# Cross attention: the last two weighted sums back to back, the projection of the token part behind them

**Profiler page.** One profiled execution on the slowest core, in us unless ns is written; L12 is line 12 of the kernel. 1 busy time (PEld: TensorE's weight loads), 2 busy tenths in 40 slices (PEclk: granted clock), 3 DMA queues, 4 the chain that ended last, 5 costly groups with the idle time before them and its releaser, 6 DMA issues. The chain is left out here.

```text
span 1949.9 us, 28689 instructions
## 1 busy us (share of the span) xinstructions
PE 1608.5 (82%) x8600; PEld 1352.9 (69%) x8600; DVE 1270.7 (65%) x1879; ACT 903.3 (46%) x1313; POOL 485.8 (25%) x473
## 2 busy tenths in 40 slices
PE   4899899989999939797888879776699999999800
PEld 3777777777777727665766667565599999999700
DVE  6888888888888735651842743543677777777655
ACT  5665666655666524411512422420366666666500
POOL 1121111121111111104204203203233333333276
PEclk8999999999999969688789779878799999999955
DMA  7756666656666439600000000000587777777787
GB/s 249 243 200 204 224 230 227 213 190 219 227 226 215 155 120 355 249 12 11 11 32 22 11 32 22 6 17 25 197 295 282 282 279 289 278 284 278 260 269 248
DMA packets 106483, 350.26 MB, mean 180 GB/s; under 512 B 20688, under 2 KB 21584, under 8 KB 99152
## 3 DMA queue, kind: packets, MB, share of 16 engines
q1 hardware_dynamic: 90960, 305.75, 44.5%
q0 software_dynamic: 15488, 44.09, 7.0%
HBM read 282.52 MB, written 67.27 MB: 179 GB/s over the span
## 5 line engine op out<-in xcount | busy, mean ns | idle before, releaser
L490 DVE TENSOR_TENSOR xa_ctx_lo<-xa_raw,xa_ctx_hi 128x1024 fp32r<-128x1024 f32 x256 | 321.0, 1280 | 50.4 <-ACT xa_ctx_hi L359 47.7
L359 ACT ACTIVATE xa_ctx_hi<-xa_raw 128x1024 fp32r<-128x1024 f32 x256 | 264.8, 1056 | 118.2 <-PE xa_summed L84 54.6
L1712 POOL DMA_INDIRECT ex_xg<-normed_rows,ex_pair_token x104 | 158.7, 1526 | 322.4 <-issue 233.6
L82 PE MATMUL ex_up<-ex_xT_hi,ex_w_hi 128*128 128x256 f32 x784 | 224.5, 286 | 1.6 <-issue 1.6
L1830 DVE TENSOR_TENSOR ex_w_lo<-ex_w_raw,ex_w_hi 128x2048 fp32r<-128x2048 f32 x99 | 174.7, 1764 | 77.7 <-ACT ex_w_hi L1731 76.6
L83 PE MATMUL ex_up<-ex_xT_lo,ex_w_hi 128*128 128x256 f32 x784 | 219.9, 281 | 0.0
L84 PE MATMUL ex_up<-ex_xT_hi,ex_w_lo 128*128 128x256 f32 x784 | 219.6, 280 | 0.0
L82 PEld LDWEIGHTS ex_up<-ex_xT_hi,ex_w_hi 128*128 128x128 f32 x784 | 148.6, 190 | 1.8 <-issue 1.8
L1731 ACT ACTIVATE ex_w_hi<-ex_w_raw 128x2048 fp32r<-128x2048 f32 x99 | 148.5, 1501 | 0.8 <-issue 0.5
L83 PEld LDWEIGHTS ex_up<-ex_xT_lo,ex_w_hi 128*128 128x128 f32 x784 | 148.7, 190 | 0.0
L84 PEld LDWEIGHTS ex_up<-ex_xT_hi,ex_w_lo 128*128 128x128 f32 x784 | 148.4, 189 | 0.0
(11 more groups left out here) (265 smaller groups left out, 4007.1 us busy)
## 6 DMA issues: line engine op xcount, KB each, us to landing
ex_w_raw<-W_expert SPq DMA_DIRECT2D x51, 1536.0 KB, 6.4
xa_raw<-ctx_cols SPq DMA_DIRECT2D x128, 512.0 KB, 4.7
xa_raw<-ctx_rows SPq DMA_DIRECT2D x128, 512.0 KB, 4.5
y_rows<-sa_acc SPq DMA_DIRECT2D x6, 4096.0 KB, 29.0
y_rows<-ex_y SPq DMA_DIRECT2D x48, 512.0 KB, 3.2
xa_x_in<-x SPq DMA_DIRECT2D x16, 256.0 KB, 5.1
xa_raw<-W_lT SPq DMA_DIRECT2D x8, 512.0 KB, 5.0
x_rows<-xa_x SPq DMA_DIRECT2D x16, 256.0 KB, 3.7
```

What stands on the lines that cost most here:

```text
L82: nc.tensor.matmul(out, sh, mh, start=first, stop=False)
L359: return nc.scalar.activation(out, src, ACT.Copy)
L490: return V.tensor_tensor(out, raw, hi.bitcast(F32), ALU.subtract)
L1712: pool.indirect_dma_start(xg[:, u, t, :], None, normed, bass.IndirectOffsetOnAxis(ap=pair_token[:, u, t:t + 1], axis=0))\
```

**Starting point.**

| what | value |
|---|---|
| time, median of 3 | 1946.87 us |
| the profiled execution: its own time, and its span | 1951.77 us, 1949.9 us |
| PE busy, share of the span | 1608.5 us, 82% |
| DVE busy | 1270.7 us, 65% |
| ACT busy | 903.3 us, 46% |
| GpSimd busy | 485.8 us, 25% |
| cross attention, 330 to 373 us: PE, DVE, ACT, GpSimd busy of 43 | 40.35, 36.19, 26.96, 6.64 us |
| granted TensorE clock there | 1.00 |

**Reference program.**

```python
cq = jnp.einsum('bcd,bqd,d->bcq', c, q, w_cq) + b_cq
s = (c @ w_c + b_c)[:, :, None] + (q @ w_q + b_q)[:, None, :] + cq
a = jax.nn.softmax(s, axis=2)
c2q_att = jnp.einsum('bcq,bqd->bcd', a, q)            # the weighted sum, over 2048 context rows
b_att = jax.nn.softmax(jnp.max(s, axis=2), axis=1)
q2c_att = jnp.einsum('bc,bcd->bd', b_att, c)[:, None, :]
x = jnp.concatenate([c, c2q_att, c * c2q_att, c * q2c_att], axis=-1)   # the last is the token part
z = x @ W_l.T + b_l
```

**Patch.** The same operations, in another order on every engine. On PE, the turning of the last group of probabilities moves up from behind `gather(b, 2)` to behind `gather(b, 1)`, and `project(3, ...)`, the projection of the token part, moves from before `gather(b, 3)` to behind it. ACT, DVE and GpSimd are reordered along with it; `token_part` on DVE is split in two, and its second half comes after the norm of the next batch.

```diff
 GpSimd, step
                 token_maximum(b)
+                if more:
+                    inverse_spread(b + 1)
+                hold(b)
                 x_plus_bias(b, r, i)
-                hold(b)
-                if more:
-                    inverse_spread(b + 1)
                 token_part_low(b)
 ScalarE, step
                 probsT_high(b, 2)
+                if more:
+                    cols_high(b + 1, 2)
+                probsT_high(b, 3)
                 token_part_high(b)
                 if more:
-                    cols_high(b + 1, 2)
                     normed_turned(b + 1)
+                    normed_high(b + 1)
                     cols_high(b + 1, 3)
-                    normed_high(b + 1)
                     normed_weighted_high(b + 1)
-                probsT_high(b, 3)
-                if more:
                     cols_high(b + 1, 4)
 VectorE, step (token_mean is the first half of the old token_part)
                 if more:
                     norm_moments(b + 1, 1 - r, i + r)
+                token_mean(b)
+                probsT_low(b, 2)
+                if more:
+                    norm(b + 1, 1 - r)
                 token_part(b)
-                if more:
-                    norm(b + 1, 1 - r)
-                probsT_low(b, 2)
+                probsT_low(b, 3)
                 if more:
                     cols_low(b + 1, 0)
                     cols_low(b + 1, 1)
+                    normed_weighted(b + 1)
                     cols_low(b + 1, 2)
-                    normed_weighted(b + 1)
-                    cols_low(b + 1, 3)
                     normed_weighted_low(b + 1)
-                probsT_low(b, 3)
-                if more:
-                    for u in range(4, NU):
+                    for u in range(3, NU):
                         cols_low(b + 1, u)
 TensorE, step
                 gather(b, 1)
+                turn_probs(b, 3)
                 if more:
                     turn_normed(b + 1)
                 gather(b, 2)
-                turn_probs(b, 3)
+                gather(b, 3)
                 pe.wait_ge(cq2c_lo_done.sem, cq2c_lo_done.value(b, 1))
                 project(3, cq2c_hi, cq2c_lo, False, False).then_inc(c_projected.sem, 1)
-                gather(b, 3)
```

More of the change, by code:

```diff
@@ L341, in step @@
                 token_maximum(b)
-                x_plus_bias(b, r, i)
-                hold(b)
                 if more:
                     inverse_spread(b + 1)
+                hold(b)
+                x_plus_bias(b, r, i)
                 token_part_low(b)
@@ L550, in sums, with token_mean @@
                 V.reciprocal(row_inv[:], row_sum[:]).then_inc(sum_steps.sem, 1)
-            def token_part(b):
+            def token_mean(b):
                 dve.wait_ge(q2c_summed.sem, q2c_summed.value(b, 1))
@@ L557, in token_part @@
                 V.tensor_scalar(q2c[:], q2c_ps, tok_inv[:], None, ALU.mult).then_inc(q2c_steps.sem, 1)
+            def token_part(b):
                 dve.wait_ge(q2c_steps.sem, q2c_steps.value(b, 2))
@@ L606, in step @@
                     norm_moments(b + 1, 1 - r, i + r)
-                token_part(b)
+                token_mean(b)
+                probsT_low(b, 2)
                 if more:
                     norm(b + 1, 1 - r)
-                probsT_low(b, 2)
+                token_part(b)
+                probsT_low(b, 3)
                 if more:
```

**Forecast.** TensorE was taken to set the pace in the cross attention, 40.56 us a batch; of 2.5 us of waits a batch (38 us, 1909 us), 1.8 us over 15 batches were counted, 27 us: 1920 us, range 1904 to 1939.

**Effect.** Run time stayed within half a per cent, up by 0.48%.

The changed kernel is slightly slower: 1959.08 us (median of 6, 1956.35 to 1962.43) against 1949.68 us of the kernel before in the same series, ratio 1.0048 with a 95% interval of 1.0027 to 1.0068. That is 9.4 us more, where 27 us less were forecast. (1949.68 us is the median of six executions; the 1946.87 us from which the forecast starts is that of three of them.)

The account below looks back on a forecast made before the run.

Parts of the forecast that it names:

- 27 us less were forecast: Whole kernel: 1.8 us a batch taken as gain over 15 batches, 27 us in all, giving 1920 us.
- TensorE's two waits for turned probabilities: Cross attention, before the third (1.18 us) and fourth (1.62 us) weighted sums: both waits go, 2.5 us a batch.
- these 28.3 us over 460 us: TensorE's waits for low parts of turned probabilities before the third and fourth weighted sums, 2.5 us in a batch.
- VectorE's column units slip: Next batch's column units start some 1.7 us later on VectorE, behind norm, token part and fourth low part.
- the reserve: First exponential ends at 337.46, TensorE asks at 339.42: 2.0 us can be gained before the exponentials hold TensorE.
- the chain that ends in the exponentials: VectorE's work stays the same, so this chain should leave a batch at about its old distance from the start.
- the 1.8 us a batch: Gain taken in the cross attention out of a possible 2.5 us a batch, 27 us in all.
- The token projection, now last: TensorE's projection of the token part, moved last in the batch: its low part is ready long before.
- The strongest way to the other side: Column units and weighted norm slip; TensorE waits before scores and turning, 3 us a batch, about 1955 us; slower 0.08.

**Why the prediction was wrong.**

The main cause of the outcome: the change takes away all of TensorE's waits before the weighted sums, but it puts VectorE's four weightings of the turned norm (`normed_weighted`) in front of its low part of column unit 2 and the low part of the weighted norm in front of unit 3 (a unit is an eighth of the context of the next batch). The context passes through a ring of four raw tiles, each loaded anew when VectorE has made its low part. The tiles of units 2 and 3 come free 1.9 to 2.4 us later, so units 6 and 7 and the row units behind them land later, and the low part of the turned weighted sum, which VectorE makes behind these, comes 1.42 us later while TensorE asks for it 3.1 us earlier. TensorE waits 2.1 us a batch for it. With nothing but units 2 and 3 put back in front, that wait fell from 20.1 to 0.4 us over ten batches and the kernel took 1950.9 us beside 1959.3 us of the kernel before, a ratio of 0.9957 where the full change has 1.0048; the low part came 0.8 us earlier, and TensorE, whose scores then start later, asked for it 1.2 us later. With only the loads of units 4 to 7 cut to a quarter, the wait fell to 5.7 us and the changed kernel by 1.2%, the kernel before by nothing (0.9996).

Point by point:

- That TensorE's two waits for turned probabilities go, worth 2.5 us a batch, was right. The page shows 5.8 us of idle time before the weighted sums instead of 42.0, and the scores end 3.1 us earlier in a batch. Beside these 28.3 us over 460 us the trace of before has 4.1 us of waits before the turning of the next norm, which the prediction did not read (0.5 us after).
- That VectorE's column units slip was right for unit 0 in kind (0.4 us, not 1.7; with GpSimd's two low parts cut to 8 columns in both orders it is 1.3 us), but units 2 and 3 slipped by 2.5 and 1.9 us (medians of 15.40 to 17.85 and 17.71 to 19.59 us after the store). The prediction counted the norm, the token part and the fourth low part as standing ahead of the units. It did not count the weightings, which the diff moves ahead of unit 2.
- The step that failed is the one that set the reserve against the loss: "the chain that ends in the exponentials should therefore come out of a batch at about its old distance from the start". The first exponential was ready 39.67 us after the store that begins a batch instead of 38.44, 1.2 us later. The prediction itself had said that later loads and row units slip, and then gave that slip no price. With 4 raw tiles and about 4.5 us of load, a late release comes back one round later. That uses up the reserve from which the gain was taken. The 2.0 us were read in one batch and up to the end of the first exponential; in medians the turning came 1.7 us behind that end, and where TensorE waits for it, the turning starts 0.22 us behind it. So about 1.5 us were there, 1.2 went to the later exponentials, and the other 0.3 to the turning, which takes 1.24 us instead of 0.95 when its groups wait for their exponentials one by one. Of the 1.8 us a batch nothing is left.
- The reserve was read at one place only, the exponentials. The low part of the turned weighted sum is needed earlier: its reserve was 2.6 us (34.71 less 32.13), and 3.1 us of earlier asking plus 1.4 us of later arrival are 4.5 us, 1.9 us too much (2.0 us of wait in the median). That leaves TensorE 0.95 us ahead at this projection, and the exponentials take most of that back: from the start of this projection to the turning it needs 6.29 us in most batches instead of 5.61.
- "The token projection, now last, has its low part long before" did not hold either. GpSimd's subtraction took 3.21 us instead of 1.36, and its low part was ready 0.3 us (median) before the projection that reads it, 4.5 us in the kernel before. It cost next to nothing here (0.3 us in all), but with units 2 and 3 put back it became a wait of 0.8 us a batch.
- The strongest way to the other side, TensorE waiting before the scores and again before the turning, 3 us a batch, ending at 1955 us, is nearly what happened: 0.6 and 0.3 us a batch at these two places, and the largest wait, 2.1 us, at a place between them that the prediction did not name. A slower kernel had been given a chance of 0.08.
- VectorE blocked by GpSimd was not in the prediction. It stretches the weightings from 1.10 to 3.08 us and looks like the cause. With GpSimd's two low parts cut to 8 columns the changed kernel fell by 1.3%, but so did the old one: VectorE's busy time fell by 29.0 us in the one (1272.5 to 1243.5) and by 27.3 us in the other (1270.7 to 1243.4). The old order pays nearly the same sum at other instructions. It decides nothing between the two orders; the cut is worth 26 us in either.
- The rest of the forecast gain stays open: with both the cut and the old places of units 2 and 3 the changed kernel took 0.989 of the kernel before, the old order with the cut 0.9866. Even then the new order shows no gain; the later start of the column units is the likely reason, not shown by a run.

**What to carry to other kernels.**

When a reorder frees the busiest engine of its waits, list every item that it will ask for earlier and read the reserve of each, not only of the last; then add how much later the supplier delivers it in its new order. In a ring of few tiles the instruction that releases a tile is on the path of the load one round later: an engine's short side work, put in front of it, delays that load by up to its full length (here 3.1 us of weightings put in front of one unit went with a tile that came free 2.4 us later). A contention that stands out in the new trace must be taken out of the old kernel too before it is called the cause.

**What the runs showed of the hardware.**

An 8-column subtraction on GpSimd took 0.21 us at best, and 2.13 us (median) when it was issued during the first of two back to back subtractions of VectorE with both inputs in SBUF (the on-chip memory of the engines); the full one, 1.27 us at best in the kernel before, took 3.21 us beside two and 4.32 us beside three of them. The short one of 2.13 us ended 0.1 us, the full one of 3.21 us 1.2 us behind the last subtraction of VectorE's row, about the time that each takes by itself. So there GpSimd was not let in between two of them, but only behind the last. (In the old order the low part of the turned norm, 1.72 us, did get in behind one of them, and the next subtraction took 2.31 us instead of 1.21; what decides this stays open.) The two cases, after and before:

```profile
319.12 3.21 POOL L328 TENSOR_TENSOR xa_cq2c_lo<-xa_cq2c,xa_cq2c_hi 128x512 fp32r<-128x512 f32 x1 [2.16 <-ACT xa_cq2c_hi L359]
```

```profile
313.22 1.72 POOL L333 TENSOR_TENSOR xa_cT_lo<-xa_cT,xa_cT_hi 128x512 fp32r<-128x512 f32 x1 [2.86 <-ACT xa_cT_hi L359]
```

Once GpSimd ran, it was VectorE's turn to wait: a weighting took 1.33 us instead of 0.33. The Trainium skill, SBUF — State Buffer, section Who interferes with whom, says that a VectorE instruction with two SBUF inputs contends with a GpSimd instruction that reads SBUF; the traces agree, with the 2.13 us for GpSimd. It also says, of VectorE's two-port modes, that whichever issues first has the shared ports for its whole instruction and the other is blocked. The 1.33 us of a weighting, which has one such input beside its two columns of factors, fit this, but no row here shows in which mode it ran. That GpSimd is passed over at the boundary between two VectorE instructions is more than that page says of one instruction.

The granted clock of TensorE fell to its lower level (1.2 of 2.4 GHz) for 3.4 us in 5 of the batches after, each time at the start of the projection behind a wait of 1.9 to 2.7 us (two such waits of 2.4 us had none behind them), and in 5 batches before, in weighted sums: four right behind a wait of 1.6 us, one behind waits of 2.0 and 0.7 us. One such stretch of after and one that kept its clock, by windows (PE busy, granted clock, DMA share, GB/s):

```profile
298.40:301.80 3.40, 3.40 (x10) 0.50 0.68 228
339.80:343.20 3.40, 3.40 (x15) 1.00 0.80 214
```

Ten matmuls instead of 15 in the same time, so each stretch costs about a microsecond: the projection to the turning took 7.25 us there instead of 6.29. With units 2 and 3 put back there was no such stretch from the first store of x1 to the last. By this microsecond (an estimate) some 5 us of the 19.6 us by which that layer ended earlier than the changed one's came with the clock, in this one profiled execution; the waits that went took the stretches with them.
